# Local attention with the softmax rows turned by VectorE blocks and placed by DMA, in place of a band turned by TensorE

### Which function is being tuned?

```
shift:  the upper 64 features of x come from the token before
q, k, v = split(shift(x) @ Wqkv)            # 16 heads of 64
q, k = l2norm(q) * qs, l2norm(k) * ks;  rotary with a position scale (tables own and partner)
windows of 32 queries see their own window and the one before: 64 keys, masked to a distance of at most 32
out = softmax(8 * q @ k^T) @ v;   x = out @ Wo + x
n = layernorm(shift(x)) * g + b
a, gate = split(n @ W1 + b1);     x = a * gelu(gate) @ W2 + b2 + x
```

### What was edited?

- The band is gone. POOL multiplies `probs` by the reciprocal in place, one instruction of 128 by 512 (`weigh_probs`) in place of four of 32 by 512. One group slot later DVE turns the whole 128 by 512 by blocks of 32 by 32 (`turn_probs`, `nc.vector.transpose`) into `turned`, and SP places the blocks in `bandT` by eight DMAs (`place`): four with the keys of each window itself and four with those of the window before. `bandT` has two slots and is laid out by blocks of 32 queries. PE's twelve transposes and ACT's three copies of a group are removed.
- To make 32-key blocks, the mask, the scores, `probs` and the maxima and sums over them are laid out as (which window of keys, half and head, 32 keys); the reductions run over two dimensions.
- The sum `rotated` is made by POOL in all four groups. The multiply `qk_norm` stays on DVE, but belongs now to the group's own slot, and between the reciprocal and it stands a residual addition in groups 0, 1 and 2.
- The values are projected one slot later, and ACT copies all four groups' values. `f_in` and `f_hi` are made by ACT; POOL makes `f_n` (a sum) and `f_lo`.
- `xs_hi` and `xs_lo` have two slots; the next unit's shifted x is rounded in group 0 and split in group 2.
- The order of steps on each engine is rewritten; the end of a stack is three more passes of the same unit code. SP's weight loads stand between its placements.

The core of the diff:

```diff
@@ sync engine: placements
+            def place(at, g):
+                N, slot = at.U * GROUPS + g, (g + 1) % 2
+                sp.wait_ge(s["probs_turned"], N - 2)
+                done = placed[(g + 1) % GROUPS]
+                by_half = bandT[:, slot, 0:2 * (WINDOWS + 1) - 1, :]
+                for j in range(WINDOWS):
+                    rows = slice(j * WINDOW, (j + 1) * WINDOW)
+                    sp.dma_start(by_half[rows, j:BLOCKS:WINDOWS + 1, :], turned[rows, slot, 1, :, :]).then_inc(done, 16)
+                    if j >= 1:
+                        before = slice((j - 1) * WINDOW, j * WINDOW)
+                        sp.dma_start(by_half[before, j:BLOCKS:WINDOWS + 1, :], turned[rows, slot, 0, :, :]).then_inc(done, 16)
+                    else:
+                        sp.dma_start(by_half[P - WINDOW:P, WINDOWS, :], turned[rows, slot, 0, 1, :]).then_inc(done, 16)
@@ vector engine
-                nc.vector.tensor_copy(f_in[0:64, :], xT[0:64, bass.ds(u * T, T)])
-                nc.vector.tensor_copy(f_in[64:P, 1:T], xT[64:P, bass.ds(u * T, T - 1)]).then_inc(s["f_copied"], 1)
-                nc.vector.tensor_scalar(f_hi[:, :], f_scaled[:, :], ln_cols[:, 1:2], None, ALU.add).then_inc(s["f_rounded"], 1)
-                nc.vector.scalar_tensor_tensor(out=f_lo[:, :], in0=f_scaled[:, :], scalar=ln_cols[:, 1:2], in1=f_hi[:, :].bitcast(F32),
-                            nc.vector.tensor_copy(vals[:, g, :, :].rearrange("p a n -> p (a n)"), bank[6]).then_inc(s["v_saved"], 1)
-                            nc.vector.tensor_tensor(rotated[:, :], rot_a[:, :], rot_b[:, :], ALU.add).then_inc(s["rotated_ready"], 1)
+            def turn_probs(at, g):
+                slot = (g + 1) % 2
+                dve.wait_ge(s["weighted"], at.U * GROUPS + g - 2)
+                if on(at, g, 5):
+                    dve.wait_ge(placed[(g + 3) % GROUPS], P * (at.U if g >= 1 else at.U - 1))
+                    dve.wait_ge(s["pv_ready"], at.U * GROUPS + g - 4)
+                nc.vector.transpose(turned[:, slot, :, :, :].rearrange("p b f n -> p (b f n)"),
+                                    probs[:, slot, :, :, :].rearrange("p b x k -> p (b x k)")).then_inc(s["probs_turned"], 1)
@@ vector engine, order of one group
+                    if on(at, g, 0):
+                        rotate_qk(at, g)
+                        sum_squares(at, g)
+                    if on(at, g, 2) and not late:
+                        sum_exponentials(at, g)
+                    if on(at, g, 3):
+                        turn_probs(at, g)
+                    if on(at, g, 2) and not late:
+                        invert_sums(at, g)
+                    if g == 0 and on_unit(at, 2):
+                        update_x(2 * at.U - 2, (u + B - 2) % B)
+                    if g == 1 and on_unit(at, 3):
+                        feed_add(at, u + B - 3)
+                    if g == 2 and on_unit(at, 1):
+                        update_x(2 * at.U - 1, (u + B - 1) % B)
+                    if g == 3 and on_unit(at, 2):
+                        feed_mix(at)
+                    if on(at, g, 0) and not late:
+                        norm_qk(at, g)
+                    if on(at, g, 1):
+                        shift_scores(at, g)
@@ tensor engine, order of one group
-            def turn_probs(N, g, bank_read=None):
-                    pe.transpose(bank[4][:, h * P:(h + 1) * P], own[:, h, WINDOW:BAND], ident[:, :])
-                    pe.transpose(bank[5][:, h * P:(h + 1) * P], own[:, GH + h, WINDOW:BAND], ident[:, :])
+                    if on(at, g, 0):
+                        proj_qk(stack, at, g)
+                    if g == 3 and on_unit(at, 2):
+                        feed_gates(stack, at)
+                    if on(at, g, 1):
+                        proj_v(at, g)
+                        turn_qk(at, g)
...
+                    if on(at, g, 1):
+                        scores(at, g)
...
+                    if on(at, g, 4):
+                        attend(at, g)
@@ scalar engine, order of one group
-                nc.scalar.copy(bandT[:, :, P:BAND], bank[7][:, 0:P].rearrange("p (h q) -> p h q", h=GH)).then_inc(s["lookback_saved"], 1)
-                nc.scalar.copy(bandT[:, :, 0:P], bank[4].rearrange("p (h q) -> p h q", h=GH))
-                nc.scalar.copy(bandT[:, :, BAND:BAND + P], bank[5].rearrange("p (h q) -> p h q", h=GH)).then_inc(s["pt_saved"], 1)
+                    if on(at, g, 0):
+                        square_qk(at, g)
...
+                    elif on(at, g, 2):
+                        exponentials(at, g)
+                    if on(at, g, 1):
+                        save_values(at, g)
+                        keep_qk(at, g)
...
+                    if on(at, g, 0):
+                        inverse_norms(at, g)
...
+                    if on(at, g, 4):
+                        save_out(at, g)
@@ gpsimd
-                for j in range(P // WINDOW):
-                    to = nc.gpsimd.tensor_tensor(band[r, g % 2, :, j * WINDOW:j * WINDOW + KEYS], probs[r, g % 2, :, :],
+            def weigh_probs(at, g):
+                pool.wait_ge(s["prec_ready"], at.U * GROUPS + g - 1)
+                own = probs[:, g % 2, :, :, :]
+                nc.gpsimd.tensor_tensor(own, own, prec[:, g % 2, :].unsqueeze(1).unsqueeze(3).broadcast_to((P, 2, 2 * GH, WINDOW)),
+                                        ALU.mult).then_inc(s["weighted"], 1)
```

More of the change, by code:

```diff
@@ L268, in a_layer, with at @@
             def a_layer(layer, lag, more):
+                def at(u, parity):
+                    return Unit(U0 + layer * B + u, u, G0 + layer, layer, min(lag + u, 3) if isinstance(u, int) else 3, -1, more, parity)
                 for u in range(3):
[L270 to L273, removed]
+                    unit(at(u, u % 2))
+                with engine.Fori(0, (B - 4) // 2) as pair:
+                    for i in range(2):
+                        unit(at(pair * 2 + 3 + i, (3 + i) % 2))
+                unit(at(B - 1, 1))
             a_layer(0, 0, True)
@@ L295, in each_sequence, with first_of, prepared_weights @@
                 unit(u, u % 2, False, u == B - 1)
[L300 to L310, removed]
+        def first_of(at, u):
+            return isinstance(at.u, int) and at.u == u
+        def prepared_weights(at, g):
+            if first_of(at, B - 1) and at.more and g in (1, 2):
                 return g - 1, 1
-            if isinstance(u, int) and u == 0 and g in (0, 1):
+            if first_of(at, 0) and g in (0, 1):
                 return g + 2, 0
@@ L420, in _ @@
+            for stack in range(2):
+                each_unit(sp, stack, lambda at: unit(stack, at))
+                for at in after_units(stack):
+                    unit(stack, at)
             to = out.rearrange("b (h p) d -> p (b h) d", p=P)
@@ new lines, in feed_down @@
+            def feed_down(at):
+                if not isinstance(at.u, int) or at.u == 3:
+                    pe.wait_ge(s["w_2_loaded"], (at.G + (1 if at.past < 0 else 0)) * 48)
+                pe.wait_ge(s["f_mixed"], at.U - 2)
+                if on_unit(at, 2):
+                    pe.wait_ge(s["x_updated"], 2 * at.U - 2)
+                for m, rows in enumerate(FFN_ROWS):
+                    mm = pe.matmul(f_at[2], w2[0:rows, m, :], f_h[0:rows, m, :], start=(m == 0), stop=(m == FFN_BLOCKS - 1))
+                mm.then_inc(s["f_y"], 1)
@@ L1228, in _ @@
+            def stack_body(stack):
+                each_unit(dve, stack, lambda at: unit(stack, at))
+                for at in after_units(stack):
+                    unit(stack, at)
             last_chunk = range(CHUNKS - 1, CHUNKS)
```

857 lines of the change are left out of this document (400 added, 457 removed).

### Where does the old version spend its time?

How to read it: one execution, slowest core, us unless ns; L and a number is a source line. 1 busy time by engine, 2 the same in 40 slices (tenths; PEclk the granted TensorE clock), 3 DMA queues, 4 the chain that set the end, 5 groups by cost and what they waited for, 6 DMA issues and landing times.

```text
span 4151.5 us, 98423 instructions
## 1 busy us (share of the span) xinstructions
PE 3916.7 (94%) x37496; PEld 3187.6 (77%) x37496; DVE 3667.3 (88%) x4958; ACT 2982.4 (72%) x5916; POOL 2795.8 (67%) x2084
## 2 busy tenths in 40 slices
PE   6999999999999999997997999999999999999998
PEld 5777777777777777775886777777777777777776
DVE  6999999999999999994444899999999999999996
ACT  5777777777777777774454677777777777777775
POOL 5777777777777777771001777777777777778774
PEclk9999999999999999998998999999999999999999
DMA  1000000000000000000000000000000000000000
GB/s 64 1 0 10 19 0 10 19 0 10 19 0 10 19 0 10 19 0 11 1 0 17 1 0 1 28 0 2 28 0 2 28 0 2 28 0 1 12 0 11
DMA packets 32173, 40.47 MB, mean 10 GB/s; under 512 B 7153, under 2 KB 28014, under 8 KB 30318
## 3 DMA queue, kind: packets, MB, share of 16 engines
q1 hardware_dynamic: 31854, 36.21, 2.7%
HBM read 35.15 MB, written 1.05 MB: 9 GB/s over the span
## 4 chain that ended last, share of the span: by engine, by line
DVE 44%; PE 21%; issue 19%; POOL 11%; ACT 5%; DVEq 1%; POOLq 0%; DMA 0%; SPq 0%; ACTq 0%
DVE rot_b L1161 9%; POOL rotated L1416 6%; DVE rot_a L1158 6%; DVE qk_norm L1083 5%; DVE sqsum L1166 4%; DVE nmax L1091 4%; DVE psum_row L1071 4%; PE ps_pair L434 3%; PE ps_pair L750 3%; ACT squares L917 2%; DVE rotated L1188 2%; PE ps_pair L436 2%; PE ps_pair L435 2%; DVE f_in L1106 2%; DVE f_in L1107 2%
## 5 line engine op out<-in xcount | busy, mean ns | idle before, releaser
L1399 POOL TENSOR_TENSOR band<-probs,prec 32x512 f32<-32x512 f32 x1536 | 1868.3, 1216 | 558.6 <-DVE rotated L1188 238.9
L1416 POOL TENSOR_TENSOR rotated<-rot_a,rot_b 128x1024 f32<-128x1024 f32 x288 | 684.3, 2376 | 331.8 <-DVE rot_b L1161 289.5
L434 PE MATMUL ps_pair<-w_hi,xs_hi 128*128 128x512 f32 (+1 forms) x1536 | 627.7, 409 | 112.0 <-POOL xs_lo L1388 43.7
L1083 DVE SCALAR_TENSOR_TENSOR qk_norm<-rnorm,rotated 128x1024 f32<-128x1024 f32 x384 | 563.6, 1468 | 26.0 <-POOL rotated L1416 13.9
L1158 DVE TENSOR_TENSOR rot_a<-ps_pair,tab_a 128x1024 f32<-128x1024 f32 x384 | 467.2, 1217 | 105.2 <-ACT squares L917 103.9
L917 ACT ACTIVATE squares<-ps_pair 128x1024 f32<-128x1024 f32 x384 | 393.9, 1026 | 210.5 <-PE ps_pair L436 208.1
L435 PE MATMUL ps_pair<-w_lo,xs_hi 128*128 128x512 f32 (+1 forms) x1536 | 525.6, 342 | 0.0
L436 PE MATMUL ps_pair<-w_hi,xs_lo 128*128 128x512 f32 (+1 forms) x1536 | 524.5, 341 | 0.0
L1161 DVE TENSOR_TENSOR rot_b<-ps_pair,tab_b 128x512 f32<-128x512 f32 x768 | 490.4, 679 | 0.0
L1166 DVE TENSOR_REDUCE sqsum<-squares 128x16 f32<-128x1024 f32 x384 | 463.4, 1207 | 0.0
L434 PEld LDWEIGHTS ps_pair<-w_hi,xs_hi 128*128 128x128 f32 x1536 | 291.6, 190 | 205.4 <-ACT outT L844 86.5
(11 more groups left out here) (148 smaller groups left out, 8887.6 us busy)
## 6 DMA issues: line engine op xcount, KB each, us to landing
wqkv<-in_wqkv SPq DMA_DIRECT2D x12, 1536.0 KB, 6.5
wo<-in_L_ffn_Wo SPq DMA_DIRECT2D x12, 512.0 KB, 4.1
w<-in_L_ffn_W SPq DMA_DIRECT2D x12, 341.0 KB, 2.9
qk_rows<-in_qk_rows SPq DMA_DIRECT2D x12, 128.0 KB, 2.0
w<-in_L_ffn_W SPq DMA_DIRECT2D x12, 128.0 KB
out<-by_token SPq DMA_DIRECT2D x4, 256.0 KB, 3.1
w<-in_L_ffn_W SPq DMA_DIRECT2D x12, 42.5 KB
c_rotary<-const_rotary SPq DMA_DIRECT2D x1, 256.0 KB, 2.7
```

The costliest lines, as they stand in the source:

```text
L434: pe.matmul(to, xs_hi[:, at], w_hi[:, cols], start=True, stop=False)
L1083: nc.vector.scalar_tensor_tensor(out=qk_norm[:, :].rearrange(by_head, d=DIM_HEAD), in0=rnorm[:, :].unsqueeze(2).broadcast_to((P, TILES * 2 ...
L1399: to = nc.gpsimd.tensor_tensor(band[r, g % 2, :, j * WINDOW:j * WINDOW + KEYS], probs[r, g % 2, :, :], prec[r, g % 2, :].unsqueeze(2).broa ...
L1416: nc.gpsimd.tensor_tensor(rotated[:, :], rot_a[:, :], rot_b[:, :], ALU.add).then_inc(s["rotated_ready"], 1)
```

### How fast was the old version?

| what | value |
|---|---|
| median of the runs | 4151.22 us (3 runs, 4146.43 to 4157.39) |
| the profiled execution, span of its instructions | 4151.5 us |
| DVE busy in the span | 3667.3 us, 88% |
| PE busy in the span | 3916.7 us, 94% |
| ACT busy in the span | 2982.4 us, 72% |
| POOL busy in the span | 2795.8 us, 67% |
| granted TensorE clock, mean | 0.981 of full speed |
| the first stack, 24 to 1876 us | 48 units |
| the small attention, 1876 to 2245 us | |
| the second stack, 2245 to 4125 us | 48 units |

### Faster or slower?

Change in run time: -10.7%.

The changed kernel takes 3707.06 us (median of 4 runs, 3705.27 to 3707.86) against 4152.81 us: a ratio of 0.8927, 95% interval 0.8914 to 0.8939, 446 us less. The forecast was 3850 us with a range of 3660 to 4020: right in direction and inside the range, but the gain came out half as large again as the 302 us forecast.

A forecast was written before the change was run, and what follows sets the result against it. DVE, with PE nearly as full, was taken to bound the kernel. DVE's net 2.2 us and 0.9 of idle time give 3.1 us per unit, 298 us over 96 units: 4151.5 to 3853, forecast 3850 us, range 3660 to 4020.

The forecast's parts named there:

- DVE is what counts: In the stacks DVE is 95% busy; what is won is what DVE gives up, if PE and the chains follow.
- Relieving PE alone gives almost nothing: PE and DVE are both nearly full in the stacks, so taking work off PE only was said to win almost nothing.
- DVE's terms: DVE's work per unit: 6.70 us go, 2.36 for transposes and 2.15 for new hold-ups come, net -2.2 us.
- their new order at nothing: DVE's reductions over two dimensions read the same 512 elements, so their new order was priced at no time.
- The hold-ups: POOL ahead on shared inputs delays DVE's qk_norm: 1.0 us in groups 0 and 1, 0.15 in group 2; 2.15 per unit.
- The idle time: DVE's wait behind ACT's squares, 1.1 us per unit, mostly goes through PE's relief and the earlier split: 0.9 us saved.
- The `f_in` term: The two f_in copies leave DVE, priced at 2.26 us per unit.
- The rival without hold-ups: POOL does not get ahead of qk_norm, so 2.15 us more per unit come off: 3650 us, chance 0.14.
- The placements: SP's eight DMAs per group take some 5.1 us; their chain of 13.4 us in two periods of 17.8 stays hidden.
- decides when 8 issues and a landing take 11.1 us: Slower-kernel rival: PE's attend waits for the last placement once an issue takes 1.1 us; 4710 us at 1.5, chance 0.07.
- the strict series of 16 us: Eight placements one after another at 2 us fixed cost each, a group 12 us; left out of the sum.
- PE slows down: PE's clock falls to 0.88 in the stacks, making it level with DVE: 3920 to 3970 us, chance 0.10.

The follow-up runs named there:

- run 1: Changed kernel with a second DVE block transpose per group, into a tile nobody reads: 3955.91 us, 249 us more.
- run 2: Changed kernel with PE's eight transposes of q and k per group made twice: 3772.59 us, 66 us more.
- run 3: Kernel before the change, eight of PE's twelve band transposes per group replaced by two bf16 matmuls writing an identity: 4146.34 us, 5 us less.
- run 4: Kernel before the change, POOL's four band instructions of 32 partitions per group replaced by one of 128: 4076.26 us, 75 us less.
- run 8: Changed kernel with qk_norm put before the residual addition on DVE in groups 0 to 2: 3985.67 us, 279 us slower than the changed kernel.
- Run 10: Changed kernel with the next unit's shifted x rounded and split in group 3 again, its two slots kept: 3765.82 us, 59 us more.
- run 5: Changed kernel with POOL's product weigh_probs made to wait for the group's qk_norm: 3616.5 us, 91 us less than the changed kernel.

### Why was the prediction right, and where its sizes were off?

**DVE is what counts: right.** Runs 1 to 3 show it from both sides. "Relieving PE alone gives almost nothing" was 0.13% in run 3. But the step had a second half that it did not say: relieving DVE alone gives little as well (run 4). PE had to give something up, since its 37.0 us a unit before are more than the 34.2 that a unit takes now. It gave up 6.1, to 30.9, and run 2 shows that not all of it was needed: with 3.5 back, 0.7 was lost.

**DVE's terms: too small, by a term that was priced at nothing.** Forecast were -2.2 us a unit. The terms are start-to-start times, so this is how they are compared, as averages over 500 to 1460 us. The instructions that go, with the hold-up of `qk_norm` before, took 7.0 (priced 6.70). The transposes take 4 x 0.62 = 2.5 (priced 2.36). The new hold-ups of `qk_norm` are 1.9 (priced 2.15). The short instructions fell by 1.3, which the prediction priced at nothing ("their new order at nothing" for the reductions, and no word of the others). That makes -7.0 + 2.5 + 1.9 - 1.3 = -3.9. By busy time it is -3.3, since the gaps between short instructions do not count as busy.

The short instructions one by one: row sums fell from 0.73 to 0.62 us, the reciprocal from 0.22 to 0.12, the residual addition from 0.41 to 0.29, `f_scaled` from 0.51 to 0.40. The row sums show a condition within the kernel after: 0.59 us where the transpose follows, 0.71 in group 3, where the reciprocal, which reads them, follows at once, as it did everywhere before. `f_scaled` is alike: `f_hi`, which read it, used to follow, and now it doesn't. The reciprocal is cheaper where the transpose stands between the row sums and it (0.08 us against 0.20, with the addition behind it both times). The addition was not followed by a reader of its result in either kernel, so for it this is no reason. That the reading makes the difference was not tried by itself.

**The hold-ups: the size was nearly right, by luck.** In the groups shown they are 0.78, 0.72 and 0.39, together 1.9, in the groups named, and none in group 3. But the cause given, the residual addition between the reciprocal and `qk_norm`, is refuted by run 8. POOL's product begins right behind `rotated`, not 0.43 us after the reciprocal, and it would be first without the addition too. Group 2 loses 0.4, not 0.15.

**The idle time: right.** Priced at -0.9 us a unit for the wait behind `squares`, which fell from 52.3 to 8.2 us in the first stack, 0.9 a unit. Small new waits (12.1 us before the tables `tab_a`, 4.6 before `rot_a`) give some of it back. Run 10 puts 0.6 on the split ahead.

Together -3.9 and about -0.7 of waits, -4.65 us a unit, 446 us.

**The `f_in` term was right for a reason not given.** Its 2.26 us were taken whole from the earlier trace rows. Run 4 shows one of the two copies at 0.29 us, so at least 0.8 us of it was a hold-up by POOL. The same holds for some 0.7 us of `f_lo` (1214 ns against 484). The sum doesn't change, since the copies are gone.

**The rival without hold-ups** (3650 us) comes nearest in run 5: 3616.5. That the hold-ups lie on the path is right. Its price is not: it took 2.15 us a unit for 2.15 of hold-ups, and run 5 gave 0.9 for 1.6. It comes near 3650 only because it counted from a kernel with less gained.

**The placements: hidden, but the margin was wrong.** "With 4 us to spare" and "decides when 8 issues and a landing take 11.1 us" both fail. (By the prediction's own sum of seven issues and a landing of 2 us, its limit would also be 1.3 us an issue, not 1.1.) Twelve issues and a landing are 11 x 0.64 + 1.9 = 8.9 us and cost 0.9 us a group. The chain read in the trace after is this: from the end of the transpose to the landing 0.1 + 7 x 0.64 + 1.9 = 6.5 us (priced 5.1), attend 1.1, projection 1.7, squares 1.0, and 4.7 from there to the end of the transpose two groups on: 15.0 us against two periods of 17.0. So 2 us to spare. Four issues more are 2.6 us, which overruns that by 0.6 in two groups. Measured were 1.8 in two groups. Part of the rest stands in the queue of the kernel with 12:

```profile
1026.23 2.32 SPq L451 DMA_DIRECT2D bandT<-turned  x2
...
1039.46 0.44 SPq L422 DMA_DIRECT2D w<-in_L_ffn_W  x1
1040.08 0.31 SPq L423 DMA_DIRECT2D w<-in_L_ffn_W  x1
1040.57 0.34 SPq L424 DMA_DIRECT2D b<-in_ffn_cols  x1
```

Two issues took 2.32 us instead of 1.23, and weight loads pushed the next group's issues back to 1041.03, though its transpose had ended at 1040.50. The lower clock is a part too: the six 512-column matmuls of the projection take 0.43 to 0.49 us each where they took 0.40 to 0.45, 0.2 us a group. How much of the 1.8 us each of these makes stays open. The Trainium skill's rule on small transfers (DMA: Bandwidth & Descriptors, Rules for kernel authors) holds in its direction here: the same bytes in 12 and 15 transfers cost 348 and 849 us. The Trainium skill fits its fixed 2 us per transfer on DMAs that GpSimd issued (DMA: Bandwidth & Descriptors, Anatomy of one DMA). Here a landing takes 1.9, near to it, and in SP's queue the next transfer adds 0.64, so the strict series of 16 us did not happen.

**PE slows down:** it did not in the kernel after (0.99). It did in the slower kernels: 0.98 in run 1, 0.96 in run 8 and with 12 issues, 0.89 with 15. PE was busy 856, 872, 854 and 806 of 1000 us there, against 911 in the kernel after.

**The signs.** PE is busy 90% of the stacks, not 85%, SP's issues stand 0.64 us apart, not 0.5, and a group takes 8.6 us, not 8.9. Attend waits 2 us in 1000 for a placement, so next to nothing. The others came as written.

### What carries over to other kernels?

When two engines are nearly full, price the relief of both together: each one alone was worth 0% and 2% here, and the change, which relieves both and each by more, 11%. When two engines hold each other up, as DVE and POOL do here, ask what makes the other one free: the one that has just finished this engine's input starts its own next instruction first, and one wait on the right side was worth 91 us. A wait for a queue's last transfer needs its margin in issues, not only in bandwidth: 60% filled was all but free, 82% cost 9%.

### What did the hardware show that was not expected?

- A copy within SBUF of 32 rows keeps SP for 0.60 us and its neighbour 0.64 us away; a weight load keeps it for 0.29 to 0.44.
- A DVE copy of 64 by 255 takes 0.29 us where no POOL instruction runs beside it (run 4) and 1.08 us beside POOL's `band` instructions, nearly four times as much.
- The hold-up goes both ways: POOL's product of 1.05 us took 2.04 when `qk_norm` was first.
- The row sums of DVE cost 0.71 us when the reciprocal that reads them follows at once, and 0.59 when the transpose stands between.
